# Moving the high fp16 half of the middle rows to the vector engine, scaling the last two sequences one by one, and a new order of all engines

## The chip, the cores and the metric

The kernel runs on all 8 cores of one Trainium2 chip. Each core gets 8 of the 64 sequences and works alone; nothing is exchanged. The metric is device time in microseconds of the slowest core, as a median over runs.

## The reference

```python
def reference(x, ctx, ...):            # x, ctx: 64 x 128 x 256
    x = x + xattn(layernorm(x), ctx, ctx)   # 8 heads of 32
    x = x + ffn(layernorm(x))
# xattn, for each sequence and head
ig, fg = [q, k, v] @ igate_w.T + igate_b, [q, k, v] @ fgate_w.T + fgate_b
cs = cumsum(log_sigmoid(fg))
log_D = where(tril, cs[:, None] - cs[None, :], -inf) + ig[None, :]
D = exp(log_D - max(log_D, -1))
C = (q @ k.T) / sqrt(32) * D
h = (C / (maximum(abs(C.sum(-1)), exp(-max(log_D, -1))) + 1e-6)) @ v
xattn = layernorm over all heads of h, times ln_scale
# ffn
act_quant(x): scale = 127 / max(abs(x), per token); round(x * scale) / scale
weight_quant(w): scale = 1 / mean(abs(w)); clip(round(w * scale), -1, 1) / scale
h = act_quant(x) @ weight_quant(w1).T             # 256 -> 1024
h = silu(depthwise_conv1d(h, conv_w, width 3) + conv_b)
ffn = act_quant(h) @ weight_quant(w2).T           # 1024 -> 256
```

## The kernel before

Each engine runs a list of steps that is written out in a fixed order, and semaphores tie the lists together. An engine works through its list strictly in order, so a step that waits holds up all that stand behind it. A step is a small function; its first argument is the sequence (0 to 7), the pair of sequences or the group of hidden rows.

For a sequence `i` with two halves `c` of the heads: `turn_qk` transposes on TensorE and `copy_qk` brings the result to SBUF on the scalar engine; `gate` multiplies the gate weights, and the vector engine turns the gates of four sequences at a time into the rows of the exponents (`gate_min`, `gate_sums`, `gate_max`, `gate_parts`, `spread_parts`). `exponents(i, c)` builds the logarithm of D on TensorE, `decays(i, c)` takes the exponential on the scalar engine, `score(i, c)` multiplies q and k, `weigh(i, c)` on the vector engine forms `cmat`, `values(i)` multiplies by v. Then come `row_sum`, `normaliser`, `inverse`, `cell_rows`, `cell_stats`, `cell_moments`, `weigh_cell` on the vector engine, and the end of the cell on GpSimd (sequences 0 to 4) or on the vector engine (`finish_cell`, 5 to 7).

The middle rows are the attention's output, which the second layernorm and the first activation quantisation work on: `mid_stats`, `mid_moments` (vector engine), `rstd_mid` (GpSimd), `norm_mid` (scalar engine), `max_mid`, `scale_mid` (vector engine, a pair at a time), `quantise_mid` (scalar engine: it multiplies by the scale and adds a large constant, so that the sum is rounded), and `dequantise_mid` (vector engine: takes the constant off and multiplies by the inverse scale, fp32). The result feeds an fp16 product in two parts: a high half, the value cast to fp16, and a low half, what the cast left out. `high` is the cast, on the scalar engine; `low` subtracts it on GpSimd. `turn_ffn_in` transposes both, `copy_xt` copies them.

The feed-forward part runs over three groups of sequences (0 to 3, 4 and 5, 6 and 7) and 8 chunks of 128 hidden rows: `hidden(q, c)` on TensorE, `middle_tap`, `left_tap`, `right_tap` for the convolution's three taps (for the chunks 1, 3, 5 GpSimd adds the right one, `add_right`), `turn_hidden` transposes back to tokens, `silu` on the scalar engine, `token_max` on the vector engine reads the largest value of each half of the 1024 hidden values, `token_scale` makes the scale, `quantise(n)` on GpSimd rounds the 1024 values of sequence `n`, `turn_back` transposes, `round_back` copies, `ffn_out(n)` multiplies by w2, `finish(n)` on the vector engine adds the residual, and SyncE stores.

Both `token_max` and `token_scale` work on pairs of sequences. The output banks of `ffn_out` are shared: `ffn_out(4)` waits until `finish(3)` has read its bank.

## Time and profile before

| | us |
|---|---|
| median of 3 runs | 111.61 (111.36 to 111.92) |
| the profiled execution's own time | 111.86 |
| its span on the slowest core | 109.9 (all cores 108.7 to 109.9) |

The trace is of one execution on the slowest core; times in it count from the start of the span, and about 2 us of the execution's time lie around the span. TensorE's granted clock was at its upper level through the whole span. A row in order of time gives the start, the duration, and in brackets how long the engine had idled before it and on what. Durations of neighbours on the vector and scalar engines overlap a little, so the distance between two starts is what one instruction takes of its engine's time.

### The profile page before, as it was taken

How to read it: one execution, taken by the hardware profiler on the slowest of the kernel's cores; microseconds unless marked ns; L12 is line 12 of the kernel's file. 1: busy time of each engine (PE TensorE's matmuls, PEld its weight loads, DVE VectorE, ACT ScalarE, POOL GpSimd, SP SyncE). 2: the span in 40 equal slices, each digit the busy share in tenths (PEclk: the TensorE clock that was granted, in tenths of full speed). 3: DMA queues.
4: the chain of work that ended last, by engine and by line, in shares of the span. 5: the costliest groups of instructions: out<-in, count | busy, mean ns of one | idle time of the engine just before them, and what ended most of it. 6: DMA issues, size and time to landing. Idle time of an engine off the chain costs nothing.

```text
span 109.9 us, 2153 instructions; the slowest of 8 cores (108.7 to 109.9 us)
## 1 busy us (share of the span) xinstructions
PE 97.1 (88%) x703; PEld 71.0 (65%) x703; DVE 88.6 (81%) x242; ACT 92.8 (84%) x173; POOL 52.4 (48%) x97
## 2 busy tenths in 40 slices
PE   0999959999999999999999999777988499989790
PEld 0997847674847587673768466334857388777680
DVE  1615942975899998999999899999999999999341
ACT  0897194397989999999999899999999999996750
POOL 7907072000002888746886733837106658580700
PEclk9999999999999999999999999999999999999999
DMA  1899997300000000000000000000000000002214
GB/s 22 230 187 298 269 311 232 55 1 3 3 1 3 6 8 0 0 0 3 0 0 6 0 0 3 0 0 0 0 6 0 0 0 0 6 3 95 95 48 143
DMA packets 7186, 5.60 MB, mean 51 GB/s; under 512 B 2680, under 2 KB 6904, under 8 KB 7176
## 3 DMA queue, kind: packets, MB, share of 16 engines
q1 hardware_dynamic: 7072, 5.43, 17.6%
q10 hardware_dynamic: 104, 0.05, 0.4%
q8 instruction: 5, 0.08, 0.3%
q14 instruction: 5, 0.04, 0.1%
HBM read 4.39 MB, written 1.05 MB: 49 GB/s over the span
## 4 chain that ended last, share of the span: by engine, by line
PE 41%; DVE 33%; DMA 12%; issue 5%; ACT 2%; POOL 2%; SPq 1%; POOLq 1%
DMA ctx_rows<-in_ctx 12%; PE score L486 11%; PE bank L500 10%; DVE hid L1428 9%; DVE mx L1442 6%; DVE hid L1435 6%; PE hidden L409 4%; PE bank L395 2%; PE bank L409 2%; DVE mx L1401 2%; PE bank L457 2%; PE hidden L588 2%; PE bank L588 2%; POOL tok L1163 1%; PE hidden L457 1%
## 5 line engine op out<-in xcount | busy, mean ns | idle before, releaser
L500 PEld LDWEIGHTS bank<-vals,cmat 128*128 128x128 f32 x128 | 15.3, 192 | 1.8 <-issue 0.9
L486 PE MATMUL score<-q_heads,qk 128*128 128x512 f32 x32 | 16.2, 608 | 0.0
L1108 POOL TENSOR_SCALAR ve<-mv 128x1 f32<-128x1 f32 (+2 forms) x14 | 3.1, 225 | 26.9 <-DVE mv L1364 20.3
L500 PE MATMUL bank<-vals,cmat 128*128 128x33 f32 x128 | 15.2, 274 | 0.2 <-DVE hcell L1353 0.2
L534 PE MATMUL hidden<-xt,w1t 128*128 128x256 f16 (+1 forms) x64 | 11.6, 312 | 1.9 <-DVE hid L1435 1.2
L1320 DVE SCALAR_TENSOR_TENSOR cmat<-score,decay 128x512 f32<-128x512 f32 x16 | 10.9, 682 | 2.2 <-ACT decay L852 1.8
L1163 POOL TENSOR_SCALAR tok<-tok,q 128x1024 f32<-128x1024 f32 x8 | 8.9, 1121 | 7.6 <-DVE q L1453 7.6
L1109 POOL TENSOR_TENSOR rs<-ve,half_neg 128x1 f32<-128x1 f32 (+2 forms) x14 | 10.5, 749 | 1.2
L801 ACT ACTIVATE q_heads<-qk 32x512 f32<-32x512 f32 (+1 forms) x20 | 10.8, 539 | 0.2
L911 ACT ACTIVATE hq<-bank 128x512 f16<-128x512 f16 x16 | 9.5, 628 | 1.7 <-PE bank L571 1.6
L885 ACT ACTIVATE hid<-hidden,conv_bias,tap 128x256 f32<-128x256 f32 (+1 forms) x16 | 10.5, 664 | 0.0
L534 PEld LDWEIGHTS hidden<-xt,w1t 128*128 128x128 f16 x64 | 5.8, 98 | 6.8 <-issue 3.2
L1148 POOL TENSOR_TENSOR halves<-xn,halves 128x256 f16<-128x256 f32 x8 | 5.5, 697 | 9.6 <-ACT halves L868 9.6
L1442 DVE TENSOR_REDUCE mx<-tok 128x2 f32<-128x1024 f32 x8 | 9.6, 1210 | 0.0
L357 PE MATMUL bank<-ident_f 128*128 128x128 f32 x38 | 6.4, 350 | 2.9 <-POOL ident_h L1084 2.9
L1428 DVE SCALAR_TENSOR_TENSOR hid<-hidden,tap,hid 128x254 f32<-128x254 f32 (+1 forms) x16 | 8.9, 571 | 0.0
L357 PEld LDWEIGHTS bank<-ident_f 128*128 128x128 f32 x38 | 6.3, 262 | 2.9 <-POOL ident_h L1084 2.9
L486 PEld LDWEIGHTS score<-q_heads,qk 128*128 128x128 f32 x32 | 5.5, 190 | 3.2 <-issue 2.2
L1158 POOL TENSOR_TENSOR hid<-hid,right 128x254 f32<-128x254 f32 (+1 forms) x9 | 7.0, 785 | 0.4 <-DVE hid L1428 0.4
L571 PE MATMUL bank<-ident_h,tok 128*128 128x128 f16 x64 | 5.8, 219 | 1.4 <-POOL tok L1163 0.7
L767 ACT ACTIVATE qk<-bank 128x512 f32<-128x512 f32 x5 | 3.0, 597 | 4.1 <-PE bank L395 4.1
L534 PE MATMUL score<-xt,w1t 128*128 128x256 f16 (+1 forms) x32 | 5.6, 299 | 0.9 <-DVE hid L1435 0.8
(154 smaller groups left out, 257.2 us busy)
## 6 DMA issues: line engine op xcount, KB each, us to landing
x_in<-in_x SPq DMA_DIRECT2D x2, 512.0 KB, 8.6
ctx_rows<-in_ctx SPq DMA_DIRECT2D x2, 512.0 KB, 10.7
hid<-in_w SPq DMA_DIRECT2D x1, 1024.0 KB, 15.0
hid<-in_w SPq DMA_DIRECT2D x2, 512.0 KB, 13.3
out<-mid SPq DMA_DIRECT2D x2, 256.0 KB, 2.1
out<-mid SPq DMA_DIRECT2D x4, 128.0 KB, 1.7
keys<-parts SPq DMA_DIRECT2D x18, 2.0 KB
ln_row<-in_ln_scale SPq DMA_DIRECT2D x1, 128.0 KB, 7.6
```

The costliest lines, as they stand in the source:

```text
L357: pe.matmul(to, ident_f[:], ident_f[:], start=True, stop=True)
L486: pe.matmul(b_score[:, c, :], qk[:, i, KC + c, :], q_heads[:, i % RING, c].rearrange("p r s -> p (r s)"), start=True, stop=True).then_inc( ...
L500: mm = pe.matmul(b_cell[:, CELL * h:CELL * (h + 1)], cmat[:, i % 2, h // HALF, h % HALF, :], vals[:, i, h, :], start=True, stop=True)
L534: mm = pe.matmul(chunk_bank(q, c), w1t[:, k % KC, c * P:(c + 1) * P], xt[:, g, k, at], start=k == 0, stop=k == 2 * KC - 1)
L801: ins = act.activation(q_heads[rows, at:at + n, :, r, :], qk[rows, i:i + n, 0:KC, :], ACT.Copy)
L885: act.activation(chunk(q, c), chunk_bank(q, c), ACT.Identity, bias=conv_bias[:, c:c + 1], scale=tap[:, c, 1:2]).then_inc(mid_tap, 1)
L911: act.activation(hq[:, half * HC // 2:(half + 1) * HC // 2, i * S:(i + 1) * S], back_bank[half][:].bitcast(F16)[:, 0:4 * P].rearrange("p ( ...
L1109: return pool.tensor_tensor(rs[:, lo:lo + n], ve[:, lo:lo + n], half_neg[:, 0:n], ALU.pow)
L1163: pool.tensor_scalar(tok[:, n % SEQS, :], tok[:, n % SEQS, :], q4[:, n:n + 1], HALF_MAGIC, ALU.mult, ALU.add).then_inc(pool_quantised, 1)
L1320: dve.scalar_tensor_tensor(out=cmat[:, i % 2, c], in0=b_score[:, c, :].rearrange("p (r s) -> p r s", r=HALF), scalar=DH ** -0.5, in1=decay ...
L1428: dve.scalar_tensor_tensor(out=t[:, :, 1:], in0=h[:, :, :S - 1], scalar=tap[:, c, 0:1], in1=t[:, :, 1:], op0=ALU.mult, op1=ALU.add).then_i ...
L1442: dve.tensor_reduce(mx4[:, g, at:at + 2, half], tok[:, at:at + 2, half * HID // 2:(half + 1) * HID // 2], AX.X, ALU.max, apply_absolute_va ...
```

## The change

Three things, and a new order of every list.

- `high` moves from the scalar engine to the vector engine. It no longer casts the dequantised fp32 value, but computes it once more from the rounded one, writing fp16. `dequantise_mid` follows it and waits for it; `low` waits for `dequantise_mid`.
- `token_max` and `token_scale` work on a table `SCALED`: pairs for sequences 0 to 5, and 6 and 7 singly.
- `quantise(6)` and `quantise(7)` are done on the vector engine instead of GpSimd.

```diff
-        MAXIMA = [(i // 2, half) for seqs in FFN for half in range(2) for i in seqs[::2]]
+        SCALED = ((0, 1), (2, 3), (4, 5), (6,), (7,))
+        SCALE_OF = {n: k for k, seqs in enumerate(SCALED) for n in seqs}
+        MAXIMA = [(k, half) for seqs in FFN for half in range(2) for k in range(len(SCALED)) if SCALED[k][0] in seqs]
...
-        POOL_QUANT = (0, 1, 2, 3, 4, 5, 6, 7)
-        DVE_QUANT = ()
+        POOL_QUANT = (0, 1, 2, 3, 4, 5)
+        DVE_QUANT = (6, 7,)
...
-            def high(i):
-
-                act.wait_ge(deq_ready, i + 1)
-                act.activation(halves[:, i, 0, :], xn[:, i, :], ACT.Copy).then_inc(high_ready, 1)
-
...
             def low(i):
 
-                pool.wait_ge(high_ready, i + 1)
+                pool.wait_ge(deq_ready, i + 1)
...
+            def high(i):
+
+                dve.wait_ge(magic3, i + 1)
+                dve.tensor_scalar(halves[:, i, 0, :], xn[:, i, :], -MAGIC, deq3[:, i:i + 1], ALU.add,
+                                  ALU.mult).then_inc(high_ready, 1)
+
             def dequantise_mid(i):
 
-                dve.wait_ge(magic3, i + 1)
+                dve.wait_ge(high_ready, i + 1)
...
-            def token_max(p, half):
-
-                g, at = p // 2, p % 2 * 2
-                dve.wait_ge(silu_done, TURNS.index((2 * p + 1, half)) + 1)
-                dve.tensor_reduce(mx4[:, g, at:at + 2, half],
-                                  tok[:, at:at + 2, half * HID // 2:(half + 1) * HID // 2], AX.X, ALU.max,
+            def token_max(k, half):
+
+                first, n = SCALED[k][0], len(SCALED[k])
+                g, at = first // SEQS, first % SEQS
+                dve.wait_ge(silu_done, TURNS.index((SCALED[k][-1], half)) + 1)
+                dve.tensor_reduce(mx4[:, g, at:at + n, half],
+                                  tok[:, at:at + n, half * HID // 2:(half + 1) * HID // 2], AX.X, ALU.max,
                                   apply_absolute_value=True).then_inc(absmax, 1)
...
             def quantise(n):
 
-                dve.wait_ge(scale4, n // 2 + 1)
+                dve.wait_ge(scale4, SCALE_OF[n] + 1)
                 dve.tensor_scalar(tok[:, n % SEQS, :], tok[:, n % SEQS, :], q4[:, n:n + 1], HALF_MAGIC, ALU.mult,
                                   ALU.add).then_inc(dve_quantised, 1)
...
             values(6)
             turn_ffn_in(0)
+            exponents(7, 0)
             turn_ffn_in(1)
+            exponents(7, 1)
             score(7, 0)
             turn_ffn_in(2)
-            exponents(7, 1)
             turn_ffn_in(3)
             score(7, 1)
```

The new orders touch every engine. On TensorE `gate(4)` to `gate(7)` now stand ahead of the first `exponents`, and `score(0, 1)` behind them. Three places of the vector engine's list are shown, first before and then with the change.

Between the first group's gates and the first products. `rows` are the spread parts of the first gate group, `zmin` the first step of the second group's gates, `cmat` is `weigh(0, 0)` and `weigh(0, 1)`, `floor_log` is `floor_logs(0)`. Before:

```order
L1303 TENSOR_TENSOR rows<-parts,head_neg 96x512 x2
L1296 SCALAR_TENSOR_TENSOR floor_log<-csum,am 32x128
L1320 SCALAR_TENSOR_TENSOR cmat<-score,decay 128x512 x2
L1267 TENSOR_SCALAR zmin<-hidden,gate_bias 32x128
L1311 TENSOR_SCALAR floor_t<-bank 128x32
L1274 SCALAR_TENSOR_TENSOR csum<-zmin,softp 32x128
L1275 SCALAR_TENSOR_TENSOR am<-hidden,gate_bias,csum 32x128
```

With the change:

```order
L1290 TENSOR_TENSOR rows<-parts,head_neg 96x512 x2
L1254 TENSOR_SCALAR zmin<-hidden,gate_bias 32x128
L1283 SCALAR_TENSOR_TENSOR floor_log<-csum,am 32x128
L1261 SCALAR_TENSOR_TENSOR csum<-zmin,softp 32x128
L1262 SCALAR_TENSOR_TENSOR am<-hidden,gate_bias,csum 32x128
L1307 SCALAR_TENSOR_TENSOR cmat<-score,decay 128x512
L1268 SCALAR_TENSOR_TENSOR am<-am 32x128
L1307 SCALAR_TENSOR_TENSOR cmat<-score,decay 128x512
```

The second group's minimum, sums and maximum stood behind the first two `weigh` and now stand ahead of and between them.

After the fifth sequence's cell, around the dequantisation of sequences 1 to 3. `deq` and `q` are the inverse scale and the scale of the middle rows, `xn<-xn,deq` is `dequantise_mid`, `halves<-xn,deq` is the new `high`, `cmat` is `weigh`. Before:

```order
L1353 TENSOR_TENSOR hcell<-bank,rnorm 128x256
L1359 BN_STATS st<-hcell 128x6
L1364 BN_AGGR mv<-st 128x2
L1417 TENSOR_SCALAR xn<-xn,deq 128x256
L1388 BN_STATS st<-mid 128x6
L1372 SCALAR_TENSOR_TENSOR hcell<-hcell,mv,ln_row 128x256
L1417 TENSOR_SCALAR xn<-xn,deq 128x256
L1379 SCALAR_TENSOR_TENSOR mid<-hcell,rs,x_in 128x256
L1388 BN_STATS st<-mid 128x6
```

With the change:

```order
L1340 TENSOR_TENSOR hcell<-bank,rnorm 128x256
L1404 TENSOR_SCALAR halves<-xn,deq 128x256
L1307 SCALAR_TENSOR_TENSOR cmat<-score,decay 128x512
L1410 TENSOR_SCALAR xn<-xn,deq 128x256
L1404 TENSOR_SCALAR halves<-xn,deq 128x256
L1346 BN_STATS st<-hcell 128x6
L1351 BN_AGGR mv<-st 128x2
L1404 TENSOR_SCALAR halves<-xn,deq 128x256
L1319 TENSOR_REDUCE rowabs<-bank 128x8
L1410 TENSOR_SCALAR xn<-xn,deq 128x256
```

Before, `dequantise_mid(2)` and `(3)` stood behind the cell's statistics, with the middle rows' statistics between them; now three `high` (1, 2, 3) stand around `weigh(6, 1)` and the cell's statistics, and `mid_stats` comes behind.

The end of the list. `mx` is `token_max`, `top`, `deq`, `q`, `out` are the four steps of `token_scale`, `tok` is `quantise`, `mid` is `finish`. Before:

```order
L1442 TENSOR_REDUCE mx<-tok 128x2 x2
L1451 TENSOR_REDUCE top<-mx 128x2
L1452 TENSOR_SCALAR deq<-top 128x2
L1453 RECIPROCAL q<-deq 128x2
L1454 TENSOR_SCALAR out<-deq,w_mean 128x2
L1466 SCALAR_TENSOR_TENSOR mid<-bank,out,mid 128x256 x4
L1466 SCALAR_TENSOR_TENSOR mid<-hidden,out,mid 128x256 x2
```

With the change:

```order
L1446 TENSOR_REDUCE top<-mx 128x1
L1447 TENSOR_SCALAR deq<-top 128x1
L1448 RECIPROCAL q<-deq 128x1
L1449 TENSOR_SCALAR out<-deq,w_mean 128x1
L1454 TENSOR_SCALAR tok<-tok,q 128x1024
L1461 SCALAR_TENSOR_TENSOR mid<-bank,out,mid 128x256 x2
L1454 TENSOR_SCALAR tok<-tok,q 128x1024
L1461 SCALAR_TENSOR_TENSOR mid<-bank,out,mid 128x256 x2
L1461 SCALAR_TENSOR_TENSOR mid<-hidden,out,mid 128x256 x2
```

The second of two scales stands first here, the one for sequence 7; `quantise(6)` follows, then `finish(2)` and `finish(3)`, `quantise(7)` and the other four `finish`. Ahead of these rows stand `finish(0)`, now before the last taps, and four `token_max` of one sequence with `finish(1)` after the first of them.

## Rows read from the trace of the kernel before

**Rows 1.** The page: the span, then busy time, share of it and instructions, by engine.

```profile
span 109.9 us, 2153 instructions; the slowest of 8 cores (108.7 to 109.9 us)
...
PE 97.1 (88%) x703; PEld 71.0 (65%) x703; DVE 88.6 (81%) x242; ACT 92.8 (84%) x173; POOL 52.4 (48%) x97
```

**Rows 2.** Busy time of each engine by stretch of the span, columns in the first line.

```profile
core 3: us, PE busy (x) PEld busy (x) DVE busy (x) ACT busy (x) POOL busy (x), PEclk, DMA share, GB/s
15.30:31.30 16.00, 15.97 (x100) 10.90 (x101) 10.86 (x30) 11.41 (x25) 1.93 (x5) 1.00 0.29 76
31.30:45.00 13.70, 13.70 (x79) 9.53 (x77) 13.04 (x39) 13.54 (x19) 8.47 (x17) 1.00 0.02 4
45.00:60.80 15.80, 15.53 (x114) 10.59 (x113) 15.07 (x48) 15.56 (x33) 11.16 (x22) 1.00 0.00 2
...
64.00:80.00 16.00, 13.94 (x95) 9.08 (x94) 15.86 (x39) 15.92 (x30) 6.99 (x12) 1.00 0.01 2
80.00:97.70 17.70, 15.34 (x144) 12.21 (x142) 17.42 (x44) 17.56 (x40) 10.74 (x14) 1.00 0.00 1
```

**Rows 3.** The chain that ended last: start us, us, what.

```profile
15.33 1.09 PE bank L395 x8
...
107.32 0.48 DVE mid L1466
```

**Rows 4.** Order of time, vector engine, before the first product: start us, us, instruction, idle before.

```profile
18.75 0.34 DVE L1267 TENSOR_SCALAR zmin<-bank,gate_bias 32x128 f32<-32x128 f32 x1 [2.12 <-ACT softp L809]
...
25.95 1.35 DVE L1320 SCALAR_TENSOR_TENSOR cmat<-score,decay 128x512 f32<-128x512 f32 x2 [1.81 <-ACT decay L852]
```

**Rows 5.** dequantise_mid: all eight (ns minimum/median/maximum), then one and its successor in time.

```profile
L1417 DVE TENSOR_SCALAR xn<-xn,deq x8: 322/345/505, 50.6 to 82.1; 128x256 f32<-128x256 f32 x8
...
80.67 0.34 DVE L1417 TENSOR_SCALAR xn<-xn,deq 128x256 f32<-128x256 f32 x1
80.92 0.48 DVE L1435 SCALAR_TENSOR_TENSOR hid<-hidden,tap,hid 128x254 f32<-128x254 f32 x1
```

**Rows 6.** The casts of high on the scalar engine, all eight (ns minimum/median/maximum).

```profile
L868 ACT ACTIVATE halves<-xn x8: 417/420/452, 51.2 to 83.1; 128x256 f16<-128x256 f32 x8
```

**Rows 7.** Order of time at the last sequence: score(7, 1) on TensorE, weigh(7, 0), weigh(7, 1).

```profile
61.52 1.08 PE L486 MATMUL score<-q_heads,qk 128*128 128x512 f32 x2
...
60.84 0.69 DVE L1320 SCALAR_TENSOR_TENSOR cmat<-score,decay 128x512 f32<-128x512 f32 x1 [0.33 <-PE score L486]
...
63.41 0.68 DVE L1320 SCALAR_TENSOR_TENSOR cmat<-score,decay 128x512 f32<-128x512 f32 x1
```

**Rows 8.** Order of time in the tail: finishes, maxima, GpSimd's quantise, ffn_out(4).

```profile
97.64 0.86 DVE L1466 SCALAR_TENSOR_TENSOR mid<-bank,out,mid 128x256 f32<-128x256 f32 x2
98.42 2.44 DVE L1442 TENSOR_REDUCE mx<-tok 128x2 f32<-128x1024 f32 x2
...
101.55 2.22 POOL L1163 TENSOR_SCALAR tok<-tok,q 128x1024 f32<-128x1024 f32 x2 [3.00 <-DVE q L1453]
...
102.96 1.04 PE L588 MATMUL bank<-w2t,hq 128*128 128x256 f16 x8
...
105.37 1.91 PE L588 MATMUL hidden<-w2t,hq 128*128 128x256 f16 x16
```

**Rows 9.** Groups by line and form on the vector engine: count, busy us, mean ns.

```profile
L1388 DVE BATCH_NORM_STATS2 st<-mid 128x6 f32<-128x256 f32 x8 | 3.3, 417 | 0.1
...
L1261 DVE TENSOR_SCALAR hid<-hid 128x2048 f32<-128x2048 f32 x2 | 2.7, 1351 | 0.3 <-ACT hid L831 0.3
L1401 DVE TENSOR_REDUCE mx<-xn 128x2 f32<-128x512 f32 x4 | 2.7, 672 | 0.2 <-ACT xn L857 0.2
...
L1394 DVE BATCH_NORM_AGGREGATE mv<-st 128x2 f32<-128x6 f32 x8 | 1.0, 163 | 0.0
```

**Rows 10.** Order of time near 42 us: GpSimd, then the vector engine.

```profile
42.08 1.78 POOL L1109 TENSOR_TENSOR rs<-ve,half_neg 128x2 f32<-128x2 f32 x1
...
52.78 0.77 POOL L1109 TENSOR_TENSOR rs<-ve,half_neg 128x2 f32<-128x2 f32 x1
...
42.60 1.23 DVE L1261 TENSOR_SCALAR hid<-hid 128x2048 f32<-128x2048 f32 x1 [0.31 <-ACT hid L831]
```

More of the change, by code:

```diff
@@ L926, in _ @@
             copy_qk(1)
+            fill_rows()
             copy_qk(2)
             copy_qk(3)
+            copy_qk(4)
             spread_heads(0, 1)
[L930 removed]
             log_sigmoid(0)
```

387 lines of the change are left out of this document (194 added, 193 removed).

## The prediction

> **What bounds the kernel now.** I read the page's busy shares first, then busy time by stretch, then the chain of work that ended last, and last the order of time on each engine around the places that the change touches.
>
> The page [rows 1] shows no single bound: the scalar engine is busy for 84% of the span, the vector engine for 81%, GpSimd for 48%. A mean over 109.9 us hides that the limits change, so the stretches [rows 2] matter more. In the three stretches from 15.3 to 60.8 us TensorE is busy for 15.97 of 16.00, 13.70 of 13.70 and 15.53 of 15.80 us: it idles 0.3 us in 45. The chain of the last work [rows 3] gets onto TensorE at 15.33 us, when the second half of the context has landed, so no new order can start that stretch earlier. From 64 to 97.7 us TensorE has gaps, and the two engines behind it are full: the vector engine is busy for 15.86 of 16.00 and 17.42 of 17.70 us (0.42 us idle in 33.7), the scalar engine for 15.92 and 17.56 (0.22 idle). Work added to the vector engine in that last stretch has nowhere to go but into the time. Work taken from the scalar engine there gives back only what the vector engine can follow.
>
> **The change, part by part.**
>
> *The high halves.* Eight casts leave the scalar engine: 0.42 us each in the trace [rows 6]. Eight tensor_scalar of 128x256 from fp32 to fp16 come to the vector engine. That form isn't in the trace. The nearest is dequantise_mid, the same arithmetic from the same tile, writing fp32 [rows 5]: 0.322 to 0.505 us, median 0.345. One starts at 80.67 and the next instruction at 80.92, so one takes 0.25 us of the engine's time, 0.42 where it ran longest (0.17 more than 0.34). A narrower output could at best halve the streaming part, and nothing in the rows suggests that; I take 0.28 each, with 0.25 and 0.42 as the bounds: 8 x 0.28 = 2.2 us on the vector engine (2.0 to 3.4).
>
> On the scalar engine nothing is late because of their going, and GpSimd's low half still waits for dequantise_mid, now one instruction later on the same engine (0.28 us) but without the trip over the scalar engine. GpSimd has room.
>
> *Where the 2.2 us lie.* Four highs (0 to 3) stand before weigh(7, 1), the last attention product, four behind it. Before it the vector engine is not the limit: it waited 0.33 us for score(7, 0) at 60.84 [rows 7], and 0.66 + 0.73 us are idle from 31.3 to 60.8 [rows 2]. The 1.81 us wait for the first decay at 25.95 [rows 4] is partly filled too, because the second group of gate products now stands ahead of the first exponents, so that group's minimum and sums fit there. The order moves mid_stats(5), mid_moments(2) and weigh_cell(6) behind weigh(7, 1). So four highs (1.1 us) come in, 0.9 us goes out, and the engine arrives early. What decides is TensorE. The same products precede score(7, 1) in both orders; it started before at 61.52 and lasted 1.08 [rows 7], with 0.3 us of idle time to win over the whole way. So weigh(7, 1) starts at 62.7 us instead of 63.41: 0.7 us earlier (bounds 0 and 1.1).
>
> *Behind weigh(7, 1).* The list up to the last right_tap(2, 7) has the same taps, maxima and scales. It gains four highs (4 x 0.28 = 1.12), weigh_cell(6) (0.39, as one of the two finishes that fill 97.64 to 98.42 [rows 8]), mid_stats(5) (0.34: 0.417 less the overlap of 0.08 between neighbours), mid_moments(2) (0.16) [rows 9], and finish(0), now ahead of the last taps (0.39). Sum 2.4 us. Idle time to swallow some of it: 0.42 us in all, of which I take 0.1, since it is spread over the gaps between dependent small instructions. The taps end, at 97.64 before, moves by 2.4 - 0.7 - 0.1 = 1.6 us. I call that point T.
>
> *The tail.* Before, from T: two finishes (0.78), two maxima of two sequences (2.44), a pair's scale (GpSimd starts 0.69 after the maxima end), then GpSimd quantises both sequences in 2.22 us, until T + 6.13 [rows 8]. Now: a maximum of one sequence's half (0.60; 0.672 as a row for the same 512 elements [rows 9]), finish(1) 0.39, three more maxima 1.80, two scales 2 x 0.69, so the vector engine's quantise(6) begins at T + 4.17. Its price isn't in the trace; cut_weights, the same kind on 2048 elements in 1.351 us [rows 9], gives 0.68 for 1024, GpSimd's own 1.11 is the upper bound. It ends at T + 4.85, where GpSimd's ended at T + 5.02. Then finish(2) and finish(3) end at T + 5.63, and quantise(7) at T + 6.3, against T + 6.13. The gain of the faster engine is used up by the second scale and by the finishes put between.
>
> What the end hangs on is TensorE's last row of output products: ffn_out(4) waits for finish(3), which frees its bank. It started at 102.96 = T + 5.32 [rows 8] and starts now at about T + 5.7; but turn_back(6, 1) now stands before it, about 0.2 us that stood behind. The last two products began at T + 7.73 and lasted 1.91 [rows 8], and nothing behind ffn_out(4) but these and turn_back(7) sets their place. So the tail is as long as it was within 0.2 us, at 0.68 us per quantisation; at 1.11 us it would be 0.4 us longer.
>
> *The other moves.* fill_rows behind copy_qk(1), the memset behind the first statistics, and the gates pulled ahead of the first scores lie ahead of or inside the wait for the context at 15.33, or on engines that wait in it. I price them at nothing; if the memset were late, the gate weights would be, and the slack up to 15.33 covers that.
>
> **Sum.** 1.6 us from the taps, nothing from the tail. Against the profiled execution (111.86 us, of which 109.9 is the span and 2.0 lies around it) that is 113.5; it stood 0.25 above the median of the runs, so the forecast is 111.61 + 1.6 = **113.2 us**, slower. The bounds of the terms alone: least 2.3 - 1.1 - 0.42 = +0.8; most 1.3 + 4 x 0.42 = +3.0.
>
> **A port that two engines share.** Some rows show GpSimd and the vector engine holding each other up: GpSimd's power of 128x2 began at 42.08 and took 1.78 us while cut_weights ran on the vector engine from 42.60 for 1.23; it ended as that did, and the same power took 0.77 us at 52.78 [rows 10]. Eight dequantise_mid of the form that is now added cost 0.322 at least and 2.9 us together [rows 5], so about 0.3 us was lost to such meetings over all eight; the 0.28 contains it.
> The Trainium skill (SBUF — State Buffer, "SBUF: two separate sides") says that the port pair is an exclusive lock: a vector instruction in a 2-port mode and a GpSimd instruction never run together, and the second waits for the whole of the first. The trace agrees with it in the 1.78 us row. Were every high to meet a GpSimd instruction as often as GpSimd is busy, it would cost more than the eight rows do. That is the third rival below.
>
> **The rivals.**
>
> 1. *The idle time swallows it.* The vector engine gains 2.2 + 0.39 us before T, and has 0.66 + 0.73 + 0.14 + 0.28 = 1.8 us of idle time from 31.3 on [rows 2] plus some of the 1.81 us at 24 [rows 4]. If the new order fills nearly all of it (1.8 and 0.5), the time is 111.61 + 0.3 to 0.6: **112.0**. Against it: filling before 60.8 only makes the engine wait for TensorE at score(7, 1).
>
> 2. *A wait for the scalar engine takes its place.* high(2) and high(3) stand on the vector engine ahead of row_sum(6), and wait for quantise_mid(2) and (3), which the scalar engine reaches only after decays(6, 1) and two copies of weights. In the old order two cell steps lay between. If that wait is longer than the slack of 0.7 us before score(7, 1), weigh(7, 1) keeps its 63.4 or comes at 63.7: 0.7 to 1 us more, **114.1**. It decides from a wait of 0.7 us on.
>
> 3. *The shared port.* GpSimd is busy for 11.16 of 15.80 us around the first four highs and 6.99 + 10.74 of 33.7 around the others [rows 2]. With half an instruction of 0.7 us to wait each time: 4 x 0.71 x 0.35 + 4 x 0.53 x 0.35 = 1.7 us instead of 0.3, **114.6**. Against it: eight rows of the like instruction didn't show it.
>
> 4. *Faster: the scalar engine set the pace.* From 64 to 97.7 us it idles even less than the vector engine (0.22 us). If the vector engine only kept step with it, four casts of 0.42 less there (less about 0.1 of overlap each) bring T forward by 1.3 us: **110.3**. The point from which it decides is whether the vector engine has waits on the scalar engine in that stretch. It has 0.42 us idle of any kind, so its own work must shrink, and it grows. What could carry this rival is work that I price wrongly by more than 2.4 us.
>
> **How the numbers follow.** Forecast (about 0.9 to 2.2 us slower) 0.44; rival 1, 0.22; rival 2, 0.11; rival 3, 0.07; rival 4, 0.16. About 0.5% (0.56 us) is what a measurement of this kernel tells from no change. Rival 1 falls within it 0.14 and beyond it 0.08. Slower by over 0.5%: 0.44 + 0.11 + 0.07 + 0.08 = 0.70; within 0.14; faster 0.16. The range is 111.3 to 114.8 us: it leaves out rival 4 and the far end of rival 3, less than 2 in 10. Without rival 4 the forecast's own range is 112.5 to 113.8.
>
> **What would show it.** In the profile after: high at 0.32 to 0.40 us each; weigh(7, 1) near 62.7; the vector engine over 98% busy from there to T; T near 99.2; quantise on the vector engine 0.7 to 0.8 us as a row, and the second ending near T + 6.3; ffn_out(4) at about T + 5.6; the scalar engine with 1 to 2 us more idle time from 64 us on. The forecast is wrong if the vector engine's work between weigh(7, 1) and T takes less time than before, or if weigh(7, 1) comes before 62.3, or if TensorE ends its last products later than T + 9.9.

## The result, and the profile after

The changed kernel takes 110.95 us (median of 11 runs, 110.44 to 111.32) where the kernel before took 111.77 on the same chip: a ratio of 0.9915, 95% interval 0.9888 to 0.9941, so 0.8 us faster. The prediction said 113.2, with a range that began at 111.3. It had the sign wrong, and the time lies below its range.

To compare executions I cut each core's trace at four points. C is the start of `turn_qk(4)`, whose context half lands last (15.33 on the slowest core in [rows 3]); it moves by up to 2 us from core to core with the landing of the transfers, and no edit here touches it. The next is `weigh(7, 1)`, then the start of the last `right_tap`, then the end of the last `finish`. The lengths between them agree on all eight cores of a kernel to 0.1 us where the granted clock stayed up (x3 alone has two cores with a first length that is 0.3 us shorter), which is far finer than the times of whole executions.

| us | C to weigh(7, 1) | to the last right tap | to the end of finish(7) |
|---|---|---|---|
| before | 48.03 | 33.84 | 10.55 |
| changed | 45.51 | 35.56 | 10.56 |
| difference | -2.52 | +1.72 | +0.01 |
| predicted | -0.7 | +2.3 | 0 |

The sum, -0.79, is the measured 0.8 us. The page of the changed kernel (busy us, share, instructions), which answers to [rows 1]:

```profile
span 108.7 us, 2159 instructions; the slowest of 8 cores (107.4 to 108.7 us)
...
PE 96.9 (89%) x703; PEld 72.3 (67%) x703; DVE 91.3 (84%) x258; ACT 90.4 (83%) x165; POOL 50.6 (47%) x95
```

The vector engine's busy time grew by 2.7 us and the span fell by 1.2. The stretches that answer to [rows 2], cut near the same events (C is at 14.90 here):

```profile
core 4: us, PE busy (x) PEld busy (x) DVE busy (x) ACT busy (x) POOL busy (x), PEclk, DMA share, GB/s
14.90:30.90 16.00, 16.00 (x104) 11.62 (x103) 12.19 (x34) 14.53 (x30) 1.12 (x3) 1.00 0.30 73
30.90:44.60 13.70, 13.70 (x82) 9.47 (x81) 13.01 (x40) 12.96 (x23) 9.97 (x20) 1.00 0.02 3
44.60:59.00 14.40, 14.40 (x110) 10.52 (x109) 13.98 (x47) 13.28 (x25) 9.47 (x18) 1.00 0.01 2
62.00:78.00 16.00, 13.82 (x90) 8.34 (x88) 15.97 (x40) 15.31 (x28) 8.28 (x15) 1.00 0.00 1
78.00:96.00 18.00, 15.63 (x147) 12.78 (x147) 17.80 (x48) 17.79 (x39) 10.75 (x14) 1.00 0.01 2
```

In the first stretch the vector engine works 12.19 us instead of 10.86. The wait for the first decay [rows 4], 1.81 us before, is now filled by the second gate group (vector engine, in order of time: start, us, instruction, idle before it in brackets):

```profile
23.78 0.34 DVE L1254 TENSOR_SCALAR zmin<-hidden,gate_bias 32x128 f32<-32x128 f32 x1
24.16 0.28 DVE L1283 SCALAR_TENSOR_TENSOR floor_log<-csum,am 32x128 f32<-32x128 f32 x1
...
25.18 0.67 DVE L1307 SCALAR_TENSOR_TENSOR cmat<-score,decay 128x512 f32<-128x512 f32 x1
```

Between the first gate step and `weigh(7, 1)` the vector engine before has five rows with a wait. Three are in [rows 4], [rows 10] and [rows 7] (1.81, 0.31, 0.33 us); the other two are:

```profile
27.85 0.19 DVE L1311 TENSOR_SCALAR floor_t<-bank 128x32 f32<-128x32 f32 x1 [0.18 <-PE bank L443]
...
55.31 0.69 DVE L1401 TENSOR_REDUCE mx<-xn 128x2 f32<-128x512 f32 x1 [0.20 <-ACT xn L857]
```

Together 2.83 us. With the change one is left, and none behind `weigh(7, 1)` until the tail:

```profile
47.35 1.52 DVE L1248 TENSOR_SCALAR hid<-hid 128x2048 f32<-128x2048 f32 x1 [0.21 <-ACT hid L833]
```

So 2.62 us of waits are gone, and the stretch is 2.52 us shorter. The table splits the vector engine's time in each stretch into three: its work (for every row the shortest distance to its successor that rows of the same form have in any of six traces), the waits in brackets, and the rest, in which a row took longer than that or stood behind the one whose result it reads. The split is mine: its levels move by up to 1 us with what counts as one form, its differences between the kernels by 0.1. The first stretch begins with the first gate step here.

| vector engine, us | length | work | waits | rest |
|---|---|---|---|---|
| before, to weigh(7, 1) | 44.66 | 35.30 | 2.83 | 6.53 |
| changed | 42.04 | 35.39 | 0.21 | 6.44 |
| before, to the last right tap | 33.84 | 31.72 | 0 | 2.12 |
| changed | 35.57 | 33.94 | 0 | 1.63 |

Up to `weigh(7, 1)` the work is nearly the same (four `high` in, three other steps out) and all but one of the waits are gone. Behind it the work grows by 2.22 us, and 0.49 us comes back out of the rest.

At the end of the attention the rows that answer to [rows 7] stand without a wait. First TensorE's `score(7, 1)`, then the vector engine around `weigh(7, 0)` and `weigh(7, 1)`, in order of time:

```profile
59.31 1.08 PE L488 MATMUL score<-q_heads,qk 128*128 128x512 f32 x2
...
58.60 0.43 DVE L1346 BATCH_NORM_STATS2 st<-hcell 128x6 f32<-128x256 f32 x1
58.94 0.47 DVE L1359 SCALAR_TENSOR_TENSOR hcell<-hcell,mv,ln_row 128x256 f32<-128x256 f32 x1
59.33 0.17 DVE L1351 BATCH_NORM_AGGREGATE mv<-st 128x2 f32<-128x6 f32 x1
59.42 0.66 DVE L1307 SCALAR_TENSOR_TENSOR cmat<-score,decay 128x512 f32<-128x512 f32 x1
60.00 0.47 DVE L1366 SCALAR_TENSOR_TENSOR mid<-hcell,rs,x_in 128x256 f32<-128x256 f32 x1
60.42 0.69 DVE L1307 SCALAR_TENSOR_TENSOR cmat<-score,decay 128x512 f32<-128x512 f32 x1
```

`weigh(7, 1)` is at C + 45.52. `score(7, 1)` started at C + 44.41, where before it started at C + 46.19 [rows 3, 7] with the same instructions ahead of it: TensorE, of which the prediction says that "it idles 0.3 us in 45", came 1.78 us earlier.

These rows also show what an interleaved order gives. Here `cell_stats` (st) at 58.60 has another sequence's step behind it, and the next start is 0.34 us later. Before, `cell_moments`, which reads st, stood directly behind:

```profile
57.45 0.43 DVE L1359 BATCH_NORM_STATS2 st<-hcell 128x6 f32<-128x256 f32 x1
57.91 0.18 DVE L1364 BATCH_NORM_AGGREGATE mv<-st 128x2 f32<-128x6 f32 x1
```

and the distance is 0.46. Pulling this pair apart gives 0.12 us.

The new and the old form of the dequantisation, all eight each (ns minimum/median/maximum), to be read beside [rows 5]:

```profile
L1404 DVE TENSOR_SCALAR halves<-xn,deq x8: 322/342/348, 51.1 to 80.8; 128x256 f16<-128x256 f32 x8
...
L1410 DVE TENSOR_SCALAR xn<-xn,deq x8: 320/344/346, 51.9 to 81.3; 128x256 f32<-128x256 f32 x8
```

In this order a `high` costs what a `dequantise_mid` costs; the fp16 output makes it no shorter. The tail, answering to [rows 8] (vector engine, TensorE, then the scalar engine):

```profile
96.38 0.67 DVE L1436 TENSOR_REDUCE mx<-tok 128x1 f32<-128x512 f32 x1
...
100.26 0.74 DVE L1454 TENSOR_SCALAR tok<-tok,q 128x1024 f32<-128x1024 f32 x1
100.92 0.87 DVE L1461 SCALAR_TENSOR_TENSOR mid<-bank,out,mid 128x256 f32<-128x256 f32 x2
101.70 0.74 DVE L1454 TENSOR_SCALAR tok<-tok,q 128x1024 f32<-128x1024 f32 x1
...
101.93 1.03 PE L590 MATMUL bank<-w2t,hq 128*128 128x256 f16 x8
...
104.12 1.91 PE L590 MATMUL hidden<-w2t,hq 128*128 128x256 f16 x16
...
100.44 2.25 ACT L908 ACTIVATE hq<-bank 128x512 f16<-128x512 f16 x4 [0.47 <-PE bank L573]
```

T, the end of the taps as in the prediction, is 96.38 here. `quantise(6)` starts at T + 3.88, `quantise(7)` ends at T + 6.06, `ffn_out(4)` starts at T + 5.55 and the last `finish` ends at T + 10.17, against 10.16 before.

### The profile page after: what moved, and what is told of

Same layout as the page of the kernel before. It is cut to its first block, busy times and chain, and to the rows that moved or that the text cites. A ratio compares the mean times of both kernels' runs of the same rounds, so it can differ in the third digit from the quotient of the medians.

```text
span 108.7 us, 2159 instructions; the slowest of 8 cores (107.4 to 108.7 us)
## 1 busy us (share of the span) xinstructions
PE 96.9 (89%) x703; PEld 72.3 (67%) x703; DVE 91.3 (84%) x258; ACT 90.4 (83%) x165; POOL 50.6 (47%) x95
## 3 DMA queue, kind: packets, MB, share of 16 engines
HBM read 4.39 MB, written 1.05 MB: 50 GB/s over the span
## 4 chain that ended last, share of the span: by engine, by line
PE 58%; DVE 34%; issue 2%; ACT 2%; POOL 2%; POOLq 0%; DVEq 0%; ACTq 0%
PE score L488 11%; PE bank L502 11%; DVE hid L1421 10%; PE bank L359 7%; DVE hid L1428 7%; DVE mx L1436 6%; PE bank L411 4%; PE bank L590 3%; PE hidden L411 3%; PE bank L397 2%; PE bank L573 2%; PE bank L459 2%; PE bank L438 2%; PE hidden L590 2%; PE bank L478 2%
## 5 line engine op out<-in xcount | busy, mean ns | idle before, releaser
L1098 POOL TENSOR_TENSOR rs<-ve,half_neg 128x1 f32<-128x1 f32 (+2 forms) x14 | 9.7, 695 | 1.2
L359 PE MATMUL bank<-ident_f 128*128 128x128 f32 x38 | 7.5, 388 | 2.9 <-POOL ident_h L1073 2.9
L1436 DVE TENSOR_REDUCE mx<-tok 128x2 f32<-128x1024 f32 (+1 forms) x10 | 9.8, 994 | 0.0
L359 PEld LDWEIGHTS bank<-ident_f 128*128 128x128 f32 x38 | 7.3, 300 | 2.9 <-POOL ident_h L1073 2.9
L1152 POOL TENSOR_SCALAR tok<-tok,q 128x1024 f32<-128x1024 f32 x6 | 6.7, 1119 | 3.7 <-DVE q L1448 3.7
L590 PE MATMUL bank<-w2t,hq 128*128 128x256 f16 x48 | 6.2, 272 | 0.0
```

Of the source, the lines that this page charges most:

```text
L359: pe.matmul(to, ident_f[:], ident_f[:], start=True, stop=True)
L590: mm = pe.matmul(out_bank[n], hq[:, c, i * S:(i + 1) * S], w2t[:, c, :], start=c == 0 and not second, stop=c == HC - 1 and not first)
L1098: return pool.tensor_tensor(rs[:, lo:lo + n], ve[:, lo:lo + n], half_neg[:, 0:n], ALU.pow)
L1436: dve.tensor_reduce(mx4[:, g, at:at + n, half], tok[:, at:at + n, half * HID // 2:(half + 1) * HID // 2], AX.X, ALU.max, apply_absolute_va ...
```

## The experiments

Twelve kernels. Each ratio is against runs of the kernel before on the same chip at the same time. The lengths, of all but x5; those of x1 and x2 are of cores whose granted clock stayed up, but for the upper figure of x1's range:

| us | C to weigh(7, 1) | to the last right tap | to the end | ratio of times |
|---|---|---|---|---|
| before | 48.03 | 33.84 | 10.55 | |
| changed | 45.51 | 35.56 | 10.56 | 0.9915 |
| x4 early only | 47.07 | 33.84 | 10.55 | 0.9917 |
| x11 gates only | 47.54 | 33.85 | 10.55 | 1.0015 |
| x10 steps back | 46.60 | 34.51 | 10.57 | 0.9936 |
| x2 high only | 49.08 | 35.76 | 10.55 | 1.0403 |
| x1 high back | 47.05 | 38.1 to 39.1 | 10.57 | 1.0454 |
| x7 scalar engine load | 45.51 | 36.48 | 10.56 | 1.0022 |
| x3 tail only | 48.03 | 33.84 | 11.18 | 1.0059 |
| x6 finishes first | 45.51 | 35.56 | 11.52 | 1.0015 |
| x8 early order and tail | 47.07 | 35.07 | 11.52 | 1.0129 |
| x9 join | 45.55 | 39.0 | 10.79 | 1.0279 |
| x12 second join | 46.59 | 36.27 | 10.55 | 1.0105 |

### Which bound stands before weigh(7, 1)

**The early order alone (x4).** The kernel before, with the changed lists as far as the third sequence's first products (TensorE to `exponents(2, 0)`, the scalar engine to `decays(1, 1)`, the vector engine to `weigh(2, 0)`). Its core, on the vector engine:

```diff
             spread_parts(0, 1)
+            gate_min(1)
             floor_logs(0)
+            gate_sums(1)
             weigh(0, 0)
+            gate_max(1)
             weigh(0, 1)
-            gate_min(1)
+            gate_parts(1)
             floor_rows(0)
-            gate_sums(1)
-            gate_max(1)
-            gate_parts(1)
```

> The kernel before, with the new order only up to exponents(2, 0) on TensorE, decays(1, 1) on the scalar engine and weigh(2, 0) on the vector engine; high, scales and quantisation as before. Theory A1 (the early order, gates ahead of the first exponents, gives the lead): weigh(7, 1) at 46.5 us or less from turn_qk(4) instead of 48.0, and the kernel 1.3 us or more faster than before. Theory B or a gain made by the middle of the lists: the lead of 0.7 to 1 us at values(1) is lost on the way, weigh(7, 1) stays above 47.5, time within 0.6 us of before.

Measured: 111.02 us, ratio 0.9917 (0.9883 to 0.9952), the same time as the whole change. `weigh(7, 1)` comes 0.96 us earlier, which lies between the numbers of the two theories, and nothing behind it moves. So an early order is worth 1 us, 40 us later in the list, and all that the change does besides it nets nothing. By the split above the vector engine's waits fell from 2.83 to 0.72 us, but only 0.96 us of these 2.11 came back: the same 120 steps took 1.14 us more in longer rows and dependent neighbours. Two rows make up 0.8 us of that, `floor_logs(1)` with 0.72 us (0.25 before) and a `normaliser` with 0.57 (0.16). Both now run beside GpSimd; for the first (x4, core 4: GpSimd, then the vector engine):

```profile
34.53 0.61 POOL L1129 TENSOR_TENSOR hcell<-hcell,rs 128x256 f32<-128x256 f32 x1
...
34.56 0.72 DVE L1296 SCALAR_TENSOR_TENSOR floor_log<-csum,am 32x128 f32<-32x128 f32 x1
```

The vector engine's row ends at 35.28, 0.14 us behind GpSimd's. A wait that an order fills is given back in full only if the steps don't meet something else.

**The gates alone (x11).** The same, but only to `gate(7)`, `log_sigmoid(1)` and `gate_max(1)`.

> The kernel before, with the changed order only up to gate(7) on TensorE, log_sigmoid(1) on the scalar engine and gate_max(1) on the vector engine: the second gate group's products, minimum, sums and maximum ahead of or between the first products, all that follows in the old order. If the 0.97 us that the early order gives come from filling the vector engine's wait for the first decay (1.81 us), this alone gives 0.7 to 1.0 us to weigh(7, 1). Rival (the gain comes from the order of the later scores, exponents and cell steps up to the third sequence): 0 to 0.3 us.

Measured: 47.54 instead of 48.03, so 0.49 us, half of what x4 gives. The other half lies in the order of the first cells. Neither theory's number was met. The whole time doesn't show it: 111.66 us, ratio 1.0015 (0.9985 to 1.0046). TensorE's clock hides part of it: in eight of the ten executions one to four cores had a mean granted clock of 0.984 or 0.985 and spans of 109.4 us or more, where most cores at full clock took 107.4 to 109.2.

**The high halves alone, in the old order (x2).** `high(i)` on the vector engine directly ahead of `dequantise_mid(i)`, the scalar engine's casts gone, all else as before:

```diff
+            high(0)
             dequantise_mid(0)
             weigh(5, 1)
...
+            high(1)
             dequantise_mid(1)
```

> The kernel before, in its old order, with the eight high moved to the vector engine, each right ahead of its dequantise_mid; nothing else. Theory A (the new order makes the gain, the move of high costs): slower than before by about 1.5 to 2.2 us, with weigh(7, 1) no earlier from the start of turn_qk(4) than the 48.0 us of before, and the last right_tap 1.1 us later behind it. Theory B (the scalar engine's relief makes the gain): weigh(7, 1) comes at least 1 us earlier from turn_qk(4), and the time is within 0.6 us of before.

Measured: 116.48 us, ratio 1.0403 (1.0367 to 1.0440). That is slower, as theory A said, but by twice its 1.5 to 2.2 us or more. `weigh(7, 1)` is 1.05 us later. That this equals four `high` of 0.26 is chance: here they cost more, and the waits of 0.20 us for the scalar engine and of 0.33 for `score(7, 0)` are gone, so these took some of it in. What a `high` costs in this order (x2, core 5: the vector engine, then GpSimd):

```profile
49.85 0.51 DVE L1404 TENSOR_SCALAR halves<-xn,deq 128x256 f16<-128x256 f32 x1
...
58.88 0.76 DVE L1404 TENSOR_SCALAR halves<-xn,deq 128x256 f16<-128x256 f32 x1
...
67.18 0.34 DVE L1404 TENSOR_SCALAR halves<-xn,deq 128x256 f16<-128x256 f32 x1
67.56 0.35 DVE L1410 TENSOR_SCALAR xn<-xn,deq 128x256 f32<-128x256 f32 x1
...
49.48 0.73 POOL L1117 TENSOR_TENSOR mid<-hcell,x_in 128x256 f32<-128x256 f32 x1
...
58.62 0.87 POOL L1135 TENSOR_TENSOR halves<-xn,halves 128x256 f16<-128x256 f32 x1
```

With the `dequantise_mid` that waits for it directly behind, the next start comes 0.38 us after a `high` of 0.34 us, where it is 0.26 in the changed kernel. And two of the first four took 0.51 and 0.76 us: each began while a GpSimd instruction ran and ended 0.15 us behind it. Behind `weigh(7, 1)` the stretch is 1.92 us longer: four of 0.26, and 0.9 us of the same two kinds. That makes 3.0 us; most of the remaining 1.5 came from TensorE's clock (last section).

**Three steps put back (x10).** The changed kernel, but `mid_stats(5)`, `mid_moments(2)` and `weigh_cell(6)` stand ahead of `weigh(7, 1)` again:

```diff
             finish_cell(5)
+            mid_stats(5)
+            mid_moments(2)
+            weigh_cell(6)
             weigh(7, 1)
-            weigh_cell(6)
-            mid_stats(5)
             finish_cell(6)
-            mid_moments(2)
```

> The changed kernel, but mid_stats(5), mid_moments(2) and weigh_cell(6) stand before weigh(7, 1) again, as in the kernel before. Theory (the vector engine is the bound up to weigh(7, 1)): weigh(7, 1) comes 0.7 to 0.9 us later (46.3 instead of 45.51 after the start) and the stretch behind is as much shorter (34.7 instead of 35.56); the whole the same. Rival, the step of the prediction (TensorE's score(7, 1) is the bound and the vector engine waits for it): weigh(7, 1) later by at most 0.3, the stretch behind 0.8 shorter, the whole 0.5 to 0.6 faster.

Measured: 110.93 us, ratio 0.9936 (0.9909 to 0.9963), the same as the changed kernel. The first stretch is 1.09 us longer, the second 1.05 shorter: what stands ahead of `weigh(7, 1)` costs there all that it works, and 0.2 us more than the 0.89 of my sum, which I put down, untested, to its dependents around it. TensorE has the product ready well ahead (x10, core 4, TensorE then the vector engine, in order of time):

```profile
57.99 1.08 PE L488 MATMUL score<-q_heads,qk 128*128 128x512 f32 x2
...
59.81 0.45 DVE L1359 SCALAR_TENSOR_TENSOR hcell<-hcell,mv,ln_row 128x256 f32<-128x256 f32 x1
60.18 0.68 DVE L1307 SCALAR_TENSOR_TENSOR cmat<-score,decay 128x512 f32<-128x512 f32 x1
```

`score(7, 1)` has ended at 59.07 and `weigh(7, 1)` starts at 60.18, without a wait. This settles it for the new order: the vector engine is the bound there, not TensorE.

x10 also has the steps of the kernel before ahead of `weigh(7, 1)`, and four `high` more. It is still 1.43 us shorter there than the kernel before. The early order gives 0.96 of that; so the order of the middle must have given the other 0.47 and the 1.04 us of four `high`, some 1.5 us. That is a difference of runs: no kernel has the middle's order alone.

### What the high halves cost, and where the scalar engine stands

**High back on the scalar engine in the new order (x1)**, at its old places there, with `dequantise_mid` left where it was.

```diff
+                act.wait_ge(deq_ready, i + 1)
+                act.activation(halves[:, i, 0, :], xn[:, i, :], ACT.Copy).then_inc(high_ready, 1)
...
-                dve.tensor_scalar(halves[:, i, 0, :], xn[:, i, :], -MAGIC, deq3[:, i:i + 1], ALU.add,
-                                  ALU.mult).then_inc(high_ready, 1)
```

> The kernel after in its new order, with high back on the scalar engine as a cast, one to three steps behind quantise_mid; singles and quantisation on the vector engine stay. Theory A: weigh(7, 1) stays at 45.5 to 46 us from turn_qk(4), the stretch from there to the last right_tap gets 1 us shorter, so up to 1 us faster than after. Theory B: the scalar engine's casts hold up its copies of weights and the decays; weigh(7, 1) comes 1 us or more later than in after, and the time is 0.5 to 1.5 us above after.

Measured: 116.97 us, ratio 1.0454 (1.0400 to 1.0507), 6.0 us above the changed kernel where theory B, whose way it went, had 0.5 to 1.5. The first stretch is 1.54 us longer than in the changed kernel, though four `high` have left the vector engine, and the second 2.6 to 3.6. On the one core whose clock stayed up the two add up to 4.1 us; most of the rest is the clock, 0.970 or 0.985 in the mean on the others.

**The casts' time on the scalar engine alone (x7).** The changed kernel with eight spare casts of 128x256 on the scalar engine, whose results nobody reads, at the places of the old ones.

```diff
+            def load(i):
+                act.activation(spare[:, i], ones_f[:].unsqueeze(1).broadcast_to([P, 2, P]), ACT.Copy)
```

> The kernel after, with eight more casts of 128x256 to fp16 on the scalar engine, of a constant into a spare tile, at the places where x1 had high; nothing waits for them. It separates the scalar engine's load from the way of high over it. If the load alone explains x1 (5 us above after): most of the 5 us. If it is the way (dequantise, cast, low, one after the other over three engines): within 1.5 us of after, with the stretch from weigh(7, 1) to the last right_tap below 36.5 us.

Measured: 112.0 us, ratio 1.0022 (0.9996 to 1.0049): nothing before `weigh(7, 1)`, 0.92 us behind it. So of x1's 4.1 us at full clock the scalar engine's time is about 0.9 us. The rest lies on the way from `dequantise_mid` over a cast to GpSimd's `low`, through lists that don't leave time for it: in x1 (core 3) TensorE stands idle for 2.38 us at 76.37 until a low half is ready. It also tells what the move of the four later casts is worth behind `weigh(7, 1)`: 0.9 us off the scalar engine, 1.04 onto the vector engine, both of them full. By these numbers that is no gain.

**The new early order undone (x5)**: the changed kernel with the old lists up to the same places as in x4.

> The kernel after, with the old order up to score(2, 0) on TensorE, decays(1, 1) on the scalar engine and weigh(2, 0) on the vector engine. Theory A1: the gain before weigh(7, 1) is gone to more than half: 46.8 us or more from turn_qk(4) instead of 45.5, and the time about 1.3 us above after. Theory B or a gain by the middle of the lists: less than 0.6 us above after.

Measured: 116.84 us, ratio 1.0442 (1.0407 to 1.0477). That is 5.9 us above the changed kernel, where neither theory had more than about 1.3. In its trace the granted clock was between 0.57 and 0.77 on six cores, so only the times and the cores' spans can be used. These say that much of it is the clock: in the other executions the slowest core had a mean granted clock of 0.955 or 0.956 and a span of 114.8 to 116.0 us, and the cores at full clock took mostly about 111, against 107.4 to 108.7 in the changed kernel. So undoing 1 us of order costs some 3 us without the clock. The later lists of the change rest on the early ones; it isn't a measure of what the early order is worth.

### The tail

**The tail's change alone in the old order (x3)**: the two tables, the scales one by one, `quantise(6)` and `quantise(7)` on the vector engine, all lists else as before.

> The kernel before with the tail of the change alone: single scales for sequences 6 and 7, both quantised on the vector engine, the finishes as in before but finish(2) and finish(3) behind quantise(6). By the walk of the prediction the tail gains nothing: 10.5 to 11.0 us from the last right_tap to the end of finish(7), against 10.55, so 0 to 0.4 us slower. Rival (the singles and the faster engine do pay): 10.2 us or less and 0.3 us or more faster.

Measured: 112.48 us, ratio 1.0059 (1.0027 to 1.0090); the tail is 0.63 us longer, a little more than the 0 to 0.45 expected. The changed kernel has it at no cost; by the lists that is because `finish(0)` is ahead of the last taps and `finish(1)` among the maxima, which no run moves alone.

**Finishes first (x6).** The changed kernel with `finish(2)` and `finish(3)` ahead of `quantise(6)`, and on TensorE `ffn_out(4)` and `ffn_out(5)` ahead of `turn_back(6, 0)`.

```diff
+            finish(2)
+            finish(3)
             quantise(6)
-            finish(2)
-            finish(3)
             quantise(7)
```

> The kernel after with finish(2) and finish(3) ahead of quantise(6), and ffn_out(4) and ffn_out(5) ahead of turn_back(6, 0). If ffn_out(4)'s wait for finish(3) sets the tail, as the prediction says, the tail falls from 10.56 to 10.0 to 10.2 us and the kernel is 0.4 us faster than after. Rival (the tail hangs on quantise(7) and the copies behind it): no change or slower by up to 0.6 us.

Measured: 111.73 us, ratio 1.0015 (0.9989 to 1.0041): 0.96 us longer in the tail, more than the rival's 0.6. `ffn_out(4)` starts earlier, at T + 5.08 instead of T + 5.55, as it should (x6, core 4: TensorE, then the scalar engine):

```profile
101.05 1.91 PE L590 MATMUL bank<-w2t,hq 128*128 128x256 f16 x16 [0.83 <-DVE mid L1461]
...
104.67 1.91 PE L590 MATMUL hidden<-w2t,hq 128*128 128x256 f16 x16
...
103.22 2.25 ACT L908 ACTIVATE hq<-bank 128x512 f16<-128x512 f16 x4 [2.10 <-PE bank L573]
```

but the scalar engine's copies of sequences 6 and 7 wait 2.10 us for the transposes that now stand behind it, and the last products wait for the copies. So the end hangs on quantise, transpose, copy, product; my reason for the tail, that it hangs on `finish(3)` and `ffn_out(4)`, was wrong, though its length came out.

**Early order with the tail, finishes first (x8)**: x4 with x3's tail, `finish(0)` and `finish(1)` moved ahead as in the changed kernel, and x6's order at the end.

> The kernel before with the early order of x4 and a tail with single scales, both quantisations on the vector engine, finish(0) ahead of the last taps, finish(2) and finish(3) ahead of quantise(6), and ffn_out(4) and ffn_out(5) ahead of turn_back(6, 0); high stays on the scalar engine. Sum of the parts: 47.07 us to weigh(7, 1), 34.2 to the last right_tap, 10.0 to 10.2 for the tail: 0.1 us faster than x4, the fastest so far. Rival (parts don't add): slower than x4 by over 0.3 us.

Measured: 113.08 us, ratio 1.0129 (1.0081 to 1.0177). The 0.96 us of the early order and x6's 0.97 are both there; `finish(0)` stood where its product wasn't ready, with a wait of 0.78 us, and the second stretch grew by 1.23, more than the 0.39 that was moved into it.

### Can the best stretches be joined?

Changed up to `weigh(7, 1)` and before from there on would be 45.5 + 33.8 + 10.6.

**First join (x9)**: the changed lists that far; then the old ones, with `high(4)` to `high(7)` on the scalar engine, and the changed tail.

> The changed kernel up to about weigh(7, 1), highs 0 to 3 on the vector engine; from there on the lists of before with high(4) to high(7) as casts on the scalar engine, and the changed tail. Theory (behind weigh(7, 1) the vector engine's own work sets the time, and 1.73 us longer there = four highs of 0.26 and 0.7 of moved steps): weigh(7, 1) 45.51 us after the start as in the changed kernel; from there to the last right tap 34.5 (33.84 + 0.89 moved steps - what idle time takes), and the whole 1.0 us faster than the changed kernel: 110.0. Rival (the trip deq, cast, low over three engines costs more where the list arrives 2.5 us earlier): 35.5 or more, and no better than the changed kernel, 111 to 112.

Measured: 114.55 us, ratio 1.0279 (1.0242 to 1.0317). The second stretch is 39.0 us, 4.5 more than expected; the rival was right, and still far too low. The late maximum of rows 4 and 5 makes the scalar engine wait, then TensorE for the low half, then the vector engine for a hidden row (core 0: scalar engine, TensorE, vector engine):

```profile
66.48 0.91 ACT L865 ACTIVATE xn<-xn,q 128x256 f32<-128x256 f32 x2 [1.16 <-DVE q L1408]
...
69.12 0.40 PE L517 MATMUL bank<-ident_h,halves 128*128 128x128 f16 x4 [1.68 <-POOL halves L1146]
...
74.67 0.75 DVE L1430 SCALAR_TENSOR_TENSOR hid<-score,tap,hid 128x508 f32<-128x508 f32 x1 [0.99 <-ACT right L895]
```

**Second join (x12)**: with x10's three steps ahead of `weigh(7, 1)`, the old tail, and the first taps ahead of that maximum.

> The changed order up to weigh(7, 1), with mid_stats(5), mid_moments(2) and weigh_cell(6) ahead of it as before, and highs 0 to 3 on the vector engine; behind it the lists of the kernel before, its tail on pairs and GpSimd too, with high(4) to high(7) as casts on the scalar engine; and behind weigh(7, 1) four steps of the vector engine (finish_cell(6), left_tap(0, 0), mid_stats(6), right_tap(0, 0)) and three of the scalar engine ahead of the maximum and the normalisation of rows 4 and 5, so that the 5 us wait of the earlier join is covered. Theory (each stretch costs what its busiest engine works, and the lists can be joined): weigh(7, 1) 46.6 after the start, the stretch behind 33.8 to 34.2, the tail 10.55: 1.1 to 1.4 us faster than before, 110.2 to 110.5. Rival (the cast's trip over the scalar engine meets a list that isn't planned for it): behind weigh(7, 1) 35 us or more, and not faster than the changed kernel.

Measured: 112.61 us, ratio 1.0105 (1.0057 to 1.0153). The first stretch and the tail are as expected, 46.59 and 10.55; the second is 36.27 instead of 33.8 to 34.2. The scalar engine still waits (core 0: scalar engine, then the vector engine):

```profile
67.97 0.42 ACT L868 ACTIVATE halves<-xn 128x256 f16<-128x256 f32 x1 [0.93 <-DVE xn L1419]
...
74.08 0.75 DVE L1430 SCALAR_TENSOR_TENSOR hid<-score,tap,hid 128x508 f32<-128x508 f32 x1 [1.00 <-ACT right L893]
```

The rival was right again. No kernel here beat the changed one; x4 and x10 are level with it. Whether a list can be found that joins the two stretches stays open.

## Why the prediction was wrong

The step that failed is the bound ahead of `weigh(7, 1)`: "What decides is TensorE", "with 0.3 us of idle time to win over the whole way", hence 62.7, "0.7 us earlier (bounds 0 and 1.1)". It came 2.52 us earlier, measured from C, and the vector engine was the bound there (x10). In [rows 7] `weigh(7, 1)` already stands 0.81 us behind the end of `score(7, 1)`, without a wait; the prediction saw that slack, and set a floor of 62.7 under it that isn't there. Point by point:

- **TensorE full for 45 us: wrong.** The 15.97 of 16.00 us are a true row and a wrong reading. TensorE is still as busy in the changed kernel, 16.00 of 16.00, 13.70 of 13.70, 14.40 of 14.40, with 1.78 us less time for the same work. A busy row of it contains waiting: before, eight transposes of the weights took 0.81 us where they took 0.61 four us earlier (TensorE, in order of time):

```profile
52.22 0.61 PE L436 MATMUL bank<-ident_h,hid 128*128 128x128 f16 x8
...
56.49 0.81 PE L436 MATMUL bank<-ident_h,hid 128*128 128x128 f16 x8
```

  The view that told it stood in [rows 2] too: weight loads were busy for 10.90 of 16.00, 9.53 of 13.70 and 10.59 of 15.80 us, so 68% of these stretches. The Trainium skill (Perfetto Trace Analysis, "Identifying the Most-Contended Engine") says that the busy share of matmuls is no good measure of how close TensorE is to its limit, since pipelined matmuls look smaller in the trace, and judges its headroom by the arithmetic done and by the busy share of the weight loads. The trace agrees on the measure: the weight loads were busy for 68% before and for 72% after (31.61 of 44.10 us), while the matmul rows said 99% and 100%. It differs on the reason: here the matmul rows look fuller than the engine is, not smaller.
- **The idle time filled: rival 1, at more than its price.** It had the mechanism, waits of the vector engine filled by the new order, and its priced waits of 1.8 and 0.5 us were near (2.62 measured). That the gain comes so close to the waits, 2.52 us, is in part luck: in x4 less than half of the filled waits came back. I wrote against it that filling them "only makes the engine wait for TensorE at score(7, 1)"; that is the failed step again. With 2.62 instead of at most 2.3, and the 0.49 us behind `weigh(7, 1)` that the prediction hadn't priced, its 112.0 becomes 111.2.
- **The early moves, "I price them at nothing": wrong.** x11, which has just the moves named there, puts them at 0.49 us, and x4, with the order of the first cells, at 0.96, no less than the whole net gain. The order of the middle, some 1.5 us by difference, stood in no term either.
- **The high halves at 0.28: right in size, for the new order.** 0.322 to 0.348 as rows, 0.26 of the engine's time, with both bounds unneeded. In the old order (x2) the same instruction took 0.38 us of the engine's time with its dependent behind it, and up to 0.76 as a row beside GpSimd: the price belongs to the place.
- **Behind weigh(7, 1), 2.4 less 0.1: half right.** The work added is 2.22 by the split above. What swallows some was not 0.1, but 0.49, in longer rows and in the gaps between dependent instructions, which aren't shown as idle.
- **The tail unchanged: right in length (+0.01), wrong in its reason** (x6). The order of the finishes matters by 1 us.
- **"On the scalar engine nothing is late because of their going": right**, and in the taps it gains nothing either; x7 puts its casts at 0.92 us there.
- **Rival 2, a wait for the scalar engine, fell:** no row of `high` has a wait. **Rival 3, the shared port, didn't come in the new order:** no `high` took longer than 0.348 us. GpSimd was busy for 9.47 of 14.40 us around the first four `high` and held none of them up; none of them began with more than 0.12 us of a GpSimd instruction still to run. But its mechanism is real, and x2 shows it: there two `high` that began in the middle of a GpSimd instruction took 0.51 and 0.76 us and ended 0.15 us behind it, as did the `dequantise_mid` of 0.505 us in [rows 5] (from 50.62, with GpSimd's `mid` from 50.24 to 50.97). The sentence of the Trainium skill that the prediction quotes (SBUF — State Buffer, "SBUF: two separate sides") fits these rows, in which the second waits for the whole of the first, better than the 1.78 us row, where GpSimd began first and the vector instruction ran its 1.23 us beside it. So the new order escaped this rival. Against it the prediction had only the eight rows of the like instruction, and one of them was such a meeting. **Rival 4, the scalar engine set the pace:** it alone had the sign (110.3), but its mechanism isn't what happened. In the taps the two engines are full together, and the vector engine's stretch got longer.

What stays open is which steps of the first cells' order give x4's second half, and which of the middle's order give its 1.5 us; neither is taken apart further.

## What to carry to other kernels

Don't take the engine with the fullest rows for the bound when it is TensorE: its matmul rows stretch over waits. Look at the engine that waits visibly at a few places and ask whether its list, without those waits, would be as long as the stretch; then the waits that an order fills, however early, come back at the end, less what the moved steps lose beside another engine (x4: 0.96 us of 2.11). And price a small step by the distance to the next start, once with a dependent and once with an independent instruction behind it: here 0.46 against 0.34 us, and 0.38 against 0.26 for `high`.

Lists like these are tuned as a whole. Half of the new order undone (x5) or the old placement in the new order (x1) cost 6 us against the changed kernel, the new placement in the old order (x2) 4.5 us against the kernel before, though the parts changed are worth 1 to 2 us by their work. About 3 to 4 us of each is there on cores whose clock stayed up; the rest is the clock's.

## What the runs showed of the hardware

TensorE's clock was granted in full in both kernels. In x2 it was not, on five of eight cores. There TensorE waited longer for the vector engine and GpSimd (1.59 and 1.00 us close together, 0.73 and 0.71 in the kernel before), and the granted clock fell behind that. Core 7 of x2, by stretch (columns as above):

```profile
86.00:88.00 2.00, 0.41 (x7) 0.27 (x5) 1.97 (x5) 1.87 (x4) 0.00 (x0) 1.00 0.00 0
88.00:90.00 2.00, 1.00 (x9) 0.69 (x9) 1.97 (x8) 1.05 (x2) 1.65 (x2) 0.83 0.00 0
90.00:92.00 2.00, 2.00 (x14) 1.56 (x12) 1.93 (x4) 1.53 (x3) 1.77 (x3) 0.50 0.00 0
92.00:94.00 2.00, 2.00 (x19) 1.73 (x17) 1.50 (x7) 1.58 (x4) 0.04 (x1) 0.82 0.00 0
```

TensorE was busy for 0.41 and 1.00 of 2.00 us, and then its clock stood at 0.50, the lower level of 1.2 GHz, for some 3 us. Core 5 did the same work with the same gaps and kept its clock:

```profile
86.00:88.00 2.00, 0.41 (x7) 0.26 (x4) 1.93 (x6) 1.75 (x4) 0.00 (x0) 1.00 0.00 0
88.00:90.00 2.00, 1.00 (x12) 0.67 (x11) 2.00 (x7) 1.20 (x3) 1.76 (x3) 1.00 0.00 0
90.00:92.00 2.00, 2.00 (x24) 1.71 (x22) 1.96 (x4) 2.00 (x5) 1.66 (x2) 1.00 0.00 0
```

On the five cores like 7 the second stretch took 36.8 to 37.2 us, on the three like 5 it took 35.76. So a move that makes TensorE wait for 1.6 and 1.0 us close together can cost 1.0 to 1.4 us more than the waits. It needn't: in x9 TensorE had waits of 1.68 and 1.29 us in the second stretch (core 0), and no core's mean granted clock was below 0.997.
